# A graph network's last convolution: gathered rows against matrices of link counts per pair of node blocks

**Trace summary.** How to read it: one execution, slowest core, us unless ns; L and a number is a source line. 1 busy time by engine, 2 the same in 40 slices (tenths; PEclk the granted TensorE clock), 3 DMA queues, 4 the chain that set the end, 5 groups by cost and what they waited for, 6 DMA issues and landing times. The chain is left out here.

```text
span 11515.9 us, 181220 instructions
## 1 busy us (share of the span) xinstructions
PE 8457.7 (73%) x45043; PEld 7065.6 (61%) x45044; DVE 6003.6 (52%) x14863; ACT 2246.1 (20%) x3991; POOL 7322.3 (64%) x7443
## 2 busy tenths in 40 slices
PE   3676798777768777777777779999974668883333
PEld 1665344466656665666666668888864567773333
DVE  9775000044434444444444458888879944443333
ACT  0000344311111111111111135555540011110000
POOL 3777777777757775777577735555530047775776
PEclk7555899877777777777777779999987778885555
DMA  1333444512142214211211158888872312221111
GB/s 31 100 110 96 132 149 142 129 53 52 52 75 53 52 52 77 52 52 52 62 52 52 52 134 254 253 253 253 253 193 84 105 47 63 63 61 24 26 26 26
DMA packets 853388, 1107.16 MB, mean 96 GB/s; under 512 B 336739, under 2 KB 530568, under 8 KB 852294
## 3 DMA queue, kind: packets, MB, share of 16 engines
q1 hardware_dynamic: 304698, 470.90, 14.3%
q0 software_dynamic: 264160, 418.34, 14.1%
q10 hardware_dynamic: 284332, 215.58, 7.3%
HBM read 896.28 MB, written 207.86 MB: 96 GB/s over the span
## 5 line engine op out<-in xcount | busy, mean ns | idle before, releaser
L1159 POOL DMA_INDIRECT gx_l<-xr,gi_l x4160 | 4005.9, 963 | 2246.0 <-issue 1264.3
L1267 DVE TENSOR_TENSOR aggT_l<-aggT_l,psum 64x128 f32 x4160 | 1158.9, 279 | 906.1 <-DVE aggT_l L1267 729.1
L1779 POOL DMA_INDIRECT gx<-xr,gi x832 | 921.0, 1107 | 959.1 <-DVEq L1866 627.8
L1790 PE MATMUL psum<-cw,xa 128*128 128x256 f32 x6656 | 1499.9, 381 | 28.5 <-DVE xa L1875 28.5
L1790 PEld LDWEIGHTS psum<-cw,xa 128*128 128x128 f32 x6656 | 1234.0, 190 | 232.9 <-issue 77.0
L1279 DVE TENSOR_TENSOR pre_s_l<-psum,gx_l 128x512 f32<-128x512 f32 x520 | 359.6, 692 | 1943.4 <-DMA gx_l<-xr,gi_l 1840.7
L1321 PE MATMUL psum<-ptab,oht 128*128 x6656 | 1145.1, 344 | 298.3 <-issue 252.2
L1321 PEld LDWEIGHTS psum<-ptab,oht 128*128 128x128 f32 x6656 | 1085.5, 255 | 396.7 <-issue 395.2
L893 POOL DMA_INDIRECT slots_s<-rec_s,row_s x806 | 812.8, 1008 | 386.9 <-issue 382.1
L1846 ACT COPY xT<-psum 32x512 f32<-32x512 f32 x1664 | 955.9, 574 | 278.5 <-PE psum L1814 261.4
L2357 POOL DMA_INDIRECT gx_l<-xr,gi_l x832 | 794.6, 955 | 318.6 <-issue 243.8
(11 more groups left out here) (355 smaller groups left out, 12013.0 us busy)
## 6 DMA issues: line engine op xcount, KB each, us to landing
wkv<-slots_d ACTq DMA_DIRECT2D x208, 568.0 KB, 6.7
kr<-keyrow_s SPq DMA_DIRECT2D x416, 256.0 KB
shb<-shT SPq DMA_DIRECT2D x1664, 64.0 KB
gx_l<-xr,gi_l POOLq DMA_INDIRECT x4992
vtab<-kv ACTq DMA_DIRECT2D x208, 256.0 KB
v_in<-vtab SPq DMA_DIRECT2D x104, 512.0 KB, 3.5
hT<-noderow SPq DMA_DIRECT2D x101, 512.0 KB
kr<-keyrow_d SPq DMA_DIRECT2D x208, 128.0 KB
```

The costliest lines, as they stand in the source:

```text
L1159: pool.indirect_dma_start(gx[j][:, c_, :], None, xr, bass.IndirectOffsetOnAxis(ap=gi[j][:, c_:c_ + 1], axis=0)).then_inc(rows_in[j].sem, 16)
L1267: ins = dve.tensor_tensor(a, a, sums(j, h), ALU.add)
L1779: pool.indirect_dma_start(gx2[r][:, t, :], None, xr2, bass.IndirectOffsetOnAxis(ap=gi1[j][:, t:t + 1], axis=0)).then_inc(rows_in1[r].sem, 16)
L1790: ins = pe.matmul(bank[2 + p][:, t % 2 * OKV:(t % 2 + 1) * OKV], xa[j][:, c, t * P:(t + 1) * P], cw[:, c, :], start=c == 0, stop=c == KC - 1)
```

**Old kernel.**

| | before |
|---|---|
| median of three runs | 11515.23 us |
| the profiled execution, own time | 11517.82 us |
| its span in the trace | 11515.9 us |
| mean granted TensorE clock | 0.764 of full |
| TensorE matmul busy | 8457.7 us (73%) |
| VectorE busy | 6003.6 us (52%) |
| GpSimd busy | 7322.3 us (64%) |
| ScalarE busy | 2246.1 us (20%) |

**Task.**

```python
def _L3_gnn_ref(x, edge_index):
    from_, to_ = (edge_index[0], edge_index[1])
    n = x.shape[0]
    deg = jax.ops.segment_sum(jnp.ones_like(to_, dtype=x.dtype), to_, num_segments=n)
    deg_inv = jnp.where(deg > 0, 1.0 / jnp.sqrt(deg), 0.0)
    norm = deg_inv[from_] * deg_inv[to_]
    m_j = norm[:, None] * x[from_]
    out = jax.ops.segment_sum(m_j, to_, num_segments=n)
    return out
```

**Patch.** A third order of the edges is made: slots grouped by pair of blocks (source block, target block), within 1432 tiles of 128. The slot of each edge is worked out on TensorE and VectorE in the turns that compute the attention's edge weights (tiles of 32 and 16 columns, `pairs_dve`, `pairs_pe`). GpSimd scatters one number per edge into it, 832 indirect DMAs in all: 312 between the attention's gathers (three per two turns) and 520 after them; the barriers from the end of the attention to the edge network no longer include GpSimd (`meet`). The numbers are loaded and split early in the edge network.

The last layer gathers nothing. Per eight tiles VectorE builds two one-hot matrices in bf16, TensorE multiplies them to eight 128x128 matrices of link counts, ScalarE copies those to SBUF as bf16, and TensorE multiplies each by the source block's rows, which are split in three bf16 parts, and accumulates in PSUM at the target block. The blocks' addresses are sixteen numbers per eight tiles, loaded into registers of TensorE at once.

The diff, cut to its core (the removed GpSimd and TensorE loops of the last layer are in the code above):

```diff
+PT = (NE + NB * NB * (P - 1)) // P
+PT = -(-PT // W) * W
+NG16 = TW // (2 * W)
...
+            u = i - COUNT_AT
+            if 0 <= u < NG16 // 2:
+                if u >= 4:
+                    dve.wait_ge(pair_counted.sem, u - 3)
+                hot_set.at(dve.tensor_tensor(hot(u, 4), node_iota[:, 0:NB].unsqueeze(1).broadcast_to([P, 4 * W, NB]),
+                                             hi8[:, u * 4 * W:(u + 1) * 4 * W].unsqueeze(2).broadcast_to([P, 4 * W, NB]), ALU.is_equal))
...
+            u = i - RANK_AT - 8
+            if 0 <= u < NG16:
+                dve.wait_ge(pair_ranked.sem, u + 1)
+                step(dve.tensor_tensor(prod.rearrange("p (t b) -> p t b", b=NB), bank[4 + u % 2][:, 0:2 * W * NB].rearrange("p (t b) -> p t b", b=NB),
+                                       hot(u, 2), ALU.mult))
+                pair_picked.at(dve.tensor_reduce(hi8[:, u * 2 * W:(u + 1) * 2 * W], prod.rearrange("p (t b) -> p t b", b=NB), AX.X, ALU.add))
+                dve.wait_ge(pair_picked.sem, pair_picked.n)
+            u = i - RANK_AT
+            if 0 <= u < NG16:
+                hot_set.at(dve.tensor_tensor(hot(u, 2), node_iota[:, 0:NB].unsqueeze(1).broadcast_to([P, 2 * W, NB]),
+                                             hi8[:, u * 2 * W:(u + 1) * 2 * W].unsqueeze(2).broadcast_to([P, 2 * W, NB]), ALU.is_equal))
+                if u >= 6:
+                    dve.wait_ge(pair_ranked.sem, u - 5)
+                diag_set.at(dve.tensor_tensor(diag(u).rearrange("p (t b) -> p t b", b=NB), ident[0:NB, 0:NB].unsqueeze(1).broadcast_to([NB, 2 * W, NB]),
+                                              pair_base[:, u * 2 * W:(u + 1) * 2 * W].unsqueeze(2).broadcast_to([NB, 2 * W, NB]), ALU.mult))
...
+            u = t - COUNT_AT - LAG
+            if 0 <= u < NG16 // 2:
+                pe.wait_ge(hot_set.sem, u + 1)
+                pe.nop(nofuse=True)
+                for k in range(4 * W):
+                    c = u * 4 * W + k
+                    ins = pe.matmul(spread_ps[:, c:c + 1], hot(u, 4)[:, k, :], ones_b[:], start=True, stop=True, skip_group_check=True)
+                pair_counted.at(ins)
...
+            u = t - RANK_AT - LAG
+            if 0 <= u < NG16:
+                pe.wait_ge(hot_set.sem, NG16 // 2 + u + 1)
+                pe.wait_ge(diag_set.sem, u + 1)
+                pe.wait_ge(pair_step.sem, 8)
+                if u >= 2:
+                    pe.wait_ge(pair_picked.sem, u - 1)
+                pe.nop(nofuse=True)
+                to = bank[4 + u % 2][:, 0:2 * W * NB]
+                pe.matmul(to, before_b[:], hot(u, 2).rearrange("p t b -> p (t b)"), start=True, stop=True, skip_group_check=True)
+                pair_ranked.at(pe.matmul(to, ones[0:NB, :], diag(u), start=False, stop=True, skip_group_check=True))
+
...
             records_dve(i)
+            pairs_dve(i)
...
+        def pair_scatter_pool(c):
+            j = c // W % 2
+            if c % W == 0 and c >= 2 * W:
+                pool.wait_ge(pair_gone[j].sem, pair_gone[j].n)
+                pool.nop(nofuse=True)
+            pair_gone[j].at(pool.indirect_dma_start(
+                pair_slots, bass.IndirectOffsetOnAxis(ap=pair_row[:, c:c + 1], axis=0), key["s"][:, c:c + 1], None,
+                bounds_check=PT * P - 1, oob_is_err=False), 16)
+
...
                         pool.indirect_dma_start(gx2[r][:, t, :], None, xr2, bass.IndirectOffsetOnAxis(ap=gi1[j][:, t:t + 1], axis=0)).then_inc(rows_in1[r].sem, 16)
-            turns(pool, G, depth1, lead1, turn, AHEAD)
+                    for c in range(SIDE * i // 2, SIDE * (i + 1) // 2):
+                        pair_scatter_pool(c)
+            pool.wait_ge(pair_set.sem, pair_set.n)
+            turns(pool, G, depth1, G + depth1, turn, AHEAD)
+            for c in range(SIDE * G // 2, TW):
+                pair_scatter_pool(c)
...
-        join()
+        meet()
         loop1.close()
...
+        def pairs_split_dve():
+            dve.wait_ge(pair_in.sem, pair_in.n)
+            dve.memset(blk_both[:], 0.0)
+            step(dve.tensor_copy(pair_int[:], pair_val[:]))
...
+
+        edge_messages("d", gather_p_features, feature=True, opening={"chunk": degrees, "sp": pairs_in_sp, "dve": pairs_split_dve})
...
+        n3, U = PT // W, W // GT
...
+        def conv_parts_dve():
+            flat = "p b f -> p (b f)"
+            left = ptab[:]
+            left3 = left.rearrange("p (b f) -> p b f", f=D)
+            step(dve.tensor_tensor(sq[:], xn[:], dinv_b, ALU.mult))
+            step(dve.tensor_copy(x_parts[:, 0, :, 0, :], sq[:]))
+            step(dve.tensor_tensor(left3, sq[:], x_parts[:, 0, :, 0, :], ALU.subtract))
+            step(dve.tensor_copy(x_parts[:, 0, :, 1, :], left3))
+            parts_set.at(dve.tensor_tensor(x_parts[:, 1, :, 0, :], left3, x_parts[:, 0, :, 1, :], ALU.subtract))
 
         def conv_dve():
             def turn(k):
                 if k.live(0):
-                    i, j = k.i(0), k.buf(0, AHEAD)
-                    if k.has(0, AHEAD):
-                        dve.wait_ge(rows_in3[j].sem, rows_in3[j].n + (k.uses(0, AHEAD) - 1) * (16 * W))
-                    dve.tensor_copy(gi[j][:], gidx["d"][:, bass.ds(i * W, W)]).then_inc(gi_set.sem, 1)
-                if k.live(3):
-                    i, b = k.i(3), k.buf(3)
-                    if k.has(3, 2):
-                        dve.wait_ge(summed.sem, summed.n + i - 1)
+                    i, j = k.i(0), k.buf(0)
+                    if k.has(0, 2):
+                        dve.wait_ge(linked.sem, linked.n + (i - 1) * U)
                     dve.tensor_tensor(
-                        ohs[b][:], node_iota[:].unsqueeze(1).broadcast_to([P, W, P]),
-                        key["d"][:, bass.ds(i * W, W)].unsqueeze(2).broadcast_to([P, W, P]), ALU.is_equal).then_inc(oh_set.sem, 1)
-                if k.live(4):
-                    i, j = k.i(4), k.buf(4)
-                    dve.wait_ge(summed.sem, summed.n + i + 1)
-                    if k.has(4, 1):
-                        dve.wait_ge(added.sem, added.n + i)
-                    dve.nop(nofuse=True)
-                    for t, b in enumerate(blocks_of(dve, "d", i)):
-                        a = conv[:, bass.ds(b * D, D)]
-                        ins = dve.tensor_tensor(a, a, bank[j][:, t * D:(t + 1) * D], ALU.add)
-                        if t < W - 1:
-                            ins.then_inc(tile_added.sem, 1)
-                            dve.wait_ge(tile_added.sem, tile_added.n + i * (W - 1) + (t + 1))
-                            dve.nop(nofuse=True)
-                    ins.then_inc(added.sem, 1)
-            turns(dve, n3, 4, 6, turn, AHEAD)
-
-        conv_pool()
+                        from_hot[j][:], node_iota[:].unsqueeze(1).broadcast_to([P, W, P]),
+                        pair_from[:, bass.ds(i * W, W)].unsqueeze(2).broadcast_to([P, W, P]), ALU.is_equal)
+                    dve.tensor_tensor(
+                        to_hot[j][:], node_iota[:].unsqueeze(1).broadcast_to([P, W, P]),
+                        pair_to[:, bass.ds(i * W, W)].unsqueeze(2).broadcast_to([P, W, P]), ALU.is_equal).then_inc(hots_set.sem, 1)
+            turns(dve, n3, depth3, lead3, turn)
+
+        def conv_pe():
+            for b in range(7):
+                pe.matmul(bank[b][:, :], zero_b[0:1, 0:P], zero_b[:], start=True, stop=True, skip_group_check=True)
+            pe.wait_ge(parts_set.sem, parts_set.n)
+            pe.nop(nofuse=True)
+            x_flat = x_parts[:].rearrange("p h b k f -> p (h b k f)")
+
+            def blocks(i):
+                both = nc.values_load_multi_w_load_instructions(
+                    blk_both[0:1, bass.ds(i * (2 * W), 2 * W)], engines=[pe.engine], min_val=0, max_val=(NB - 1) * 2 * D,
+                    skip_runtime_bounds_check_because="a tile's blocks are clamped to the last block")[1]
+                return both[0::2], both[1::2]
+
+            def link(k, q):
+                i, j = k.i(1), k.buf(1)
+                if q == 0:
+                    pe.wait_ge(hots_set.sem, hots_set.n + i + 1)
+                if q or k.has(1, 1):
+                    pe.wait_ge(link_kept.sem, link_kept.n + i * U + q)
+                pe.nop(nofuse=True)
+                for t in range(GT):
+                    ins = pe.matmul(bank[7][:, t * P:(t + 1) * P], from_hot[j][:, q * GT + t, :], to_hot[j][:, q * GT + t, :], start=True, stop=True)
+                ins.then_inc(linked.sem, 1)
+
+            def apply(k, s_, q, of, to):
+                i, j = k.i(s_), k.buf(s_)
+                if not k.live(1):
+                    pe.wait_ge(link_kept.sem, link_kept.n + (i + 1) * U)
+                    pe.nop(nofuse=True)
+                for t in range(GT):
+                    of_tile_ = links[j][:, q * GT + t, :]
+                    pe.matmul(PS[:, bass.ds(to[t], 2 * D)], of_tile_, x_flat[:, bass.ds(of[t], 2 * D)], start=False, stop=True, skip_group_check=True)
```

(221 more changed lines are left out.)

76 lines of the change are left out of this document (45 added, 31 removed).

**Estimate beforehand.** The last layer, bound by GpSimd's gathers, would become bound by TensorE's instruction stream. Terms -310 (last layer) + 45 (edge weights) + 10 (attention) + 15 (split) = -240 us give 11275 us, range 11110 to 11450.

**Effect.** Faster: a run takes 1.4% less time than it did.

The changed kernel took 11354.36 us (median of six runs, 11350.03 to 11359.0) against 11515.15 us: a ratio of 0.986 with a 95% interval of 0.9848 to 0.9873. It is 161 us faster, where 240 us were forecast.

The account below looks back on a forecast made before the run.

Parts of the forecast that it names:

- The new limit: Last layer: TensorE's instruction stream bounds the new loop at 4.4 us a turn, some 790 us for 179 turns.
- the load: Last layer, TensorE: loading sixteen block numbers costs 1.0 to 1.6 us of each turn.
- 0.124 us per matmul: Last layer, TensorE: price of a matmul with a register address, from 1.99/16; 24 matmuls cost 3.0 us a turn.
- The loop before: Last layer before the change: 832 gathers of 955 ns with 318.6 us of gaps take 1113 us, all on the path.
- So they just fit: Behind the attention: 520 scatters take 650 to 730 us, within GpSimd's idle stretch of about 750 us.
- The edge-weight stage: Turns computing edge weights: TensorE, 90% busy, gets extra small matmuls and ranks, lengthening the stage by about 45 us.
- The attention and the split: Attention: perhaps 10 us for fuller DMA queues; edge network: splitting the numbers on VectorE adds some 15 us.
- The strongest way to a slower kernel: Last layer: costly register addresses, low clock and unhidden loads make turns 6.5 us, kernel about 11640 us; slower given 0.11.

**Why the prediction was right in kind, and too large.**

The main cause of the measured outcome is the last layer. GpSimd's 832 gathers, 1063 us from the first to the last add behind them, gave way to 179 turns of 4.37 us on TensorE, 789 us in all. With the old gathering loop put back behind the new preparation the kernel took 11629 us, with the new loop 11354 us: the swap is worth 275 us, and the preparation costs 114 us against the 11515 us of before.

- **The new limit and its size were right.** The forecast named TensorE's instruction stream as the limit of the new loop, at 4.4 us a turn; the turn is 4.37 us. With fixed addresses in place of loaded ones, all matmuls kept, the turn fell to VectorE's 2.46 us and the kernel to 11008 us. Of those 346 us, the load of sixteen numbers (1.106 us on TensorE's queue) brings 195 when it is put back alone, and 16 register operations per turn that make the addresses bring 142 without it, each with the half clock that was granted beside it. The forecast had the load right at its low end (1.0 to 1.6 us) but did not name the register operations. Its 0.124 us per matmul stood in for them, and that it fits is partly luck: it came from matmuls with f32 weights in a message layer, with one register operation of 46 ns for every two, where the new loop has short bf16 matmuls at half clock with two operations per pair, of 55 and 79 ns.
- **The loop before was sized 50 us too large.** The forecast put busy time and all idle time of the gathers together, 1113 us. Of that idle time 65.3 us is the one wait ahead of the first gather, which passes while other work runs. From the first gather (10431.7) to the last add (11494.7) the loop took 1063 us. The stretch lost 270 us, not 310.
- **"So they just fit" failed, and cost 56 us.** The forecast gave 520 scatters behind the attention 650 to 730 us, within an idle stretch of GpSimd of about 750 us. They took 1.57 us each, 816 us, and VectorE stood 57.25 us at the edge network's barrier (3.67 us before). Leaving those scatters out gave 11304 us; moving 104 of them into the attention gave 11301 us and a wait of 3.59 us. The mis-sized term is the time of one scatter beside VectorE's softmax and sums: it was put at 1.25 to 1.40 us, the upper end being the attention's 1.1 us plus 0.3, but these stages have VectorE operations with two inputs in SBUF, and a scatter behind the 14.09 us scan took 14.56 us. The 128 scatters that were held lost 142 us together. The Trainium skill has a reason: by "SBUF — State Buffer", section "SBUF: two separate sides", GpSimd shares a pair of ports with VectorE operations in a two-port mode, and with those that have two SBUF inputs where the GpSimd operation reads SBUF; whichever starts first has the pair for its whole instruction, and the other stops. The trace agrees for a scatter, which reads its slots' numbers from SBUF: 14.56 us beside a scan of 14.09, 4.24 beside a two-input sum of 3.73, 0.97 beside an add that reads PSUM and beside a one-input reduction of 7.08. A scatter of 6.30 us beside a one-input copy of 5.85 us would need the two-port mode, which no run here shows; and this scatter's record starts 0.33 us before the copy's, so who started first does not settle it there.
- **The edge-weight stage was right:** 45 us forecast (for 25 turns of small matmuls and 50 of ranks; there are 26 and 52), 47 to 50 measured, and 38 to 61 us in the profiles of eight variants of the changed kernel that keep this stage. The ground given, TensorE's extra matmuls, is only part of it. By GpSimd's busy time per 50 us after the change (39 or 40 scatters in about 38 us before), two different things show:

```profile
1700.00:1750.00 50.00, 40.24 (x33) 0.78 0.34 117
1750.00:1800.00 50.00, 40.24 (x33) 0.81 0.40 131
...
1950.00:2000.00 50.00, 31.48 (x33) 0.87 0.34 115
```

  Columns are busy us (x scatters), granted clock, DMA share and GB/s. In the first 100 us GpSimd is busier with fewer scatters, 1.22 us each: VectorE runs its two-input operations over 1432 columns there (1.70 us each). Around 1950 us it is less busy and waits for the edge weights, up to 4.7 us at a time, while TensorE, with the rank matmuls between, runs some turns at half clock (0.50 granted from 1950 to 1960, 1.00 before the change). These are readings of the trace; no run parted them.
- **The attention and the split were right or nearly so:** nothing measured where 10 us were allowed, and 9 where 15 were. The strongest way to a slower kernel, 6.5 us a turn, did not come.

Together, by the two profiles: -270 + 47 + 56 + 9 = -158, against -310 + 45 + 10 + 15 = -240 forecast.

**What to carry to other kernels.**

Work moved into an engine's idle stretch takes the length that its new neighbours give it: price it with rows from that stretch, or ask which VectorE operations there read two SBUF tensors or copy a large one, and leave room at the next barrier. When matmuls take their addresses from loaded registers, count the load and each address operation as serial time of TensorE's queue; here they made, with the half clock that came with them, 1.9 of 4.4 us a turn, and without them the matmuls hid under VectorE. When an idle time is added to a loop's cost, take out the one wait ahead of its first turn.

**What the runs showed of the hardware.**

- A load of sixteen registers from SBUF took 1.106 us on TensorE's queue (1102 to 1112 ns in 180 loads), and the matmul behind it that needed one waited, 0.81 us idle; matmuls with registers made beforehand ran at the pace of fixed ones (11006 against 11008 us).
- TensorE's granted clock in the last layer was 0.50 with the loads (turns of 4.37 and 3.53 us), 0.52 with addresses made in every turn (3.17 us) and 1.00 without either (2.46 us), the same matmuls in all of them. A pair of them with fixed addresses came every 0.16 us at 0.50 and every 0.09 us at 1.00; with a register operation of 55 and one of 79 ns it came every 0.29 us at 0.50.
- GpSimd's indirect DMA, at 0.97 us, stretched to 14.56 us behind a VectorE scan of 14.09 us and stayed at 0.97 us beside a VectorE reduction of 7.08 us. VectorE lost little by it: its scans took 14.09 us with the scatters and 14.08 us without, and from the attention's end to the last add of the sums it took 2 us more than before.
